# A graph attention layer: constants in one transfer, ten early adjacency pieces instead of six, another order of the first masks

**Profile.** The page is one execution under the profiler, slowest core; times in us unless marked ns, Lnnn a source line. Parts: engine busy times, 40 slices in busy tenths (PEclk is TensorE's granted clock), DMA queues, the critical chain, the costliest instruction groups (busy, mean ns, idle before and its releaser), DMA issues.

```text
span 1709.9 us, 34432 instructions
## 1 busy us (share of the span) xinstructions
PE 1629.9 (95%) x14113; PEld 1501.4 (88%) x14113; DVE 1257.5 (74%) x2383; ACT 1188.2 (69%) x1514; POOL 70.1 (4%) x169
## 2 busy tenths in 40 slices
PE   5997669999999999999999999999999999999988
PEld 5986668999999999999999999999999999999977
DVE  4579887777787777777777877777777778777642
ACT  1567887777777777777776777777777767777322
POOL 1110000000000000000000000000000000000000
PEclk9998989999999999999999999999999999999999
DMA  7985999889889889888888898988888888888010
GB/s 180 238 229 139 249 246 223 205 199 212 207 192 214 201 207 206 206 205 206 199 211 208 191 214 203 205 208 207 206 203 201 210 211 189 215 201 198 26 38 25
DMA packets 176749, 330.49 MB, mean 193 GB/s; under 512 B 22416, under 2 KB 22608, under 8 KB 174544
## 3 DMA queue, kind: packets, MB, share of 16 engines
q1 hardware_dynamic: 101232, 185.13, 44.3%
q10 hardware_dynamic: 75360, 143.17, 36.9%
HBM read 311.41 MB, written 16.81 MB: 192 GB/s over the span
## 4 chain that ended last, share of the span: by engine, by line
PE 88%; DMA 5%; DVE 3%; ACT 3%; issue 1%; ACTq 0%; SPq 0%; POOL 0%; DVEq 0%
PE acc L763 19%; PE acc L765 19%; PE turn L807 7%; PE turn L809 7%; PE turn L808 7%; PE rowp L820 7%; PE rowp L819 7%; PE rowp L818 7%; DMA adj_ring<-in_adj 4%; PE rowp L709 3%; PE turn L690 2%; PE turn L796 1%; ACT byte_ring L570 1%; PE turn L786 1%; DMA lnc<-in_ln_b 1%; PE turn L787 1%
## 5 line engine op out<-in xcount | busy, mean ns | idle before, releaser
L763 PE MATMUL acc<-uv,edges 128*128 128x195 bf16 x4096 | 739.1, 250 | 27.3 <-DVE edges L1045 17.5
L765 PE MATMUL acc<-uv,signs 128*128 128x195 bf16 x4096 | 736.9, 250 | 0.0
L570 ACT ACTIVATE byte_ring<-adj_ring 128x2048 int8<-128x2048 int32 x250 | 474.6, 1898 | 44.6 <-DMA adj_ring<-in_adj 22.9
L763 PEld LDWEIGHTS acc<-uv,edges 128*128 128x128 fp8e4 x4096 | 406.5, 99 | 91.5 <-issue 65.3
L580 ACT ACTIVATE signs<-srows,sd_tab 128x512 int8<-128x512 f32 x549 | 433.3, 868 | 20.6 <-PE acc L765 20.6
L765 PEld LDWEIGHTS acc<-uv,signs 128*128 128x128 fp8e4 x4096 | 405.0, 99 | 0.8
L611 ACT ACTIVATE m_f<-turn,c 128x256 f32<-128x256 f32 x256 | 121.1, 473 | 363.9 <-PE turn L809 363.8
L807 PE MATMUL turn<-h,w1h 128*128 128x256 f32 x1024 | 302.6, 295 | 3.5 <-DVE h L1141 3.5
L809 PE MATMUL turn<-h,w1l 128*128 128x256 f32 x1024 | 289.1, 282 | 0.0
L808 PE MATMUL turn<-h,w1h 128*128 128x256 f32 x1024 | 289.0, 282 | 0.0
L1146 DVE TENSOR_TENSOR m_l<-m_f,m_h 128x256 fp32r<-128x256 f32 x256 | 107.6, 421 | 182.6 <-ACT m_h L612 182.6
(11 more groups left out here) (121 smaller groups left out, 1484.0 us busy)
## 6 DMA issues: line engine op xcount, KB each, us to landing
adj_ring<-in_adj SPq DMA_DIRECT2D x500, 256.0 KB, 4.2
adj_ring<-in_adj ACTq DMA_DIRECT2D x500, 256.0 KB, 5.3
xnext<-in_x SPq DMA_DIRECT2D x32, 512.0 KB, 7.1
out_rows<-xrows SPq DMA_DIRECT2D x32, 512.0 KB, 6.3
adj_ring<-in_x ACTq DMA_DIRECT2D x18, 256.0 KB, 7.9
srows<-f_src_rows SPq DMA_DIRECT2D x16, 256.0 KB, 6.3
xrows<-in_fc_wT SPq DMA_DIRECT2D x16, 256.0 KB, 7.1
adj_ring<-in_x SPq DMA_DIRECT2D x14, 256.0 KB, 8.0
```

What stands on the lines that cost most here:

```text
L570: act.activation(byte_ring[:, at, :].bitcast(I8), adj_ring[:, slot, :], ACT.Sign, scale=-1.0, bias=0.5)\
L763: pe.matmul(acc[:, s, 0:PART], eb[:, (b // 4) % 2, b % 4, P * s:P * s + P, k], uv[:, c, 0:PART], start=(c == 0), stop=(c == NT - 1), skip_ ...
L765: mm = pe.matmul(acc[:, s, PART:2 * PART], sbm[:, b % CR, P * s:P * s + P, k], uv[:, c, PART:2 * PART], start=False, stop=(c == NT - 1), s ...
```

**Timings so far.**

- time, median of 3: 1712.52 us (1712.17 to 1715.07)
- the profiled execution: 1711.63 us, span 1709.9 us
- TensorE (PE) busy: 1629.9 us, 95%
- VectorE (DVE) busy: 1257.5 us, 74%
- ScalarE (ACT) busy: 1188.2 us, 69%
- chain that ended last: PE 88%, DMA 5%, DVE 3%, ACT 3%, issue 1%
- bytes moved: 330.49 MB, 193 GB/s over the span
- busy in 40 slices of 42.7 us, tenths: PE: 5997669999999999999999999999999999999988
- DVE: 4579887777787777777777877777777778777642
- ACT: 1567887777777777777776777777777767777322
- DMA: 7985999889889889888888898988888888888010

**Task.**

```python
h = layernorm(x, ln1_g, ln1_b)                 # x: 8192 x 512 f32
Wh = h @ W                                     # 512 -> 64
e = (Wh @ a[:64])[:, None] + (Wh @ a[64:])[None, :]
e = where(e >= 0, e, 0.2 * e)
att = softmax(where(adj > 0, e, -9e15), axis=1)  # adj: 8192 x 8192 int32, 268 MB
x = x + (att @ Wh) @ fc_w.T + fc_b
h2 = layernorm(x, ln2_g, ln2_b)
m = gelu(h2 @ fc1_w.T + fc1_b)                 # 512 -> 1024
return x + m @ fc2_w.T + fc2_b                 # 1024 -> 512
```

**Modification.** The seven small inputs become one array `columns` and one transfer into `cst`; the wait for it comes ahead of the first statistics on VectorE, and the sums over the weights ahead of the first transposes on TensorE. `EARLY` goes from 6 to 10, with the further four pieces in `adj_more`, which lies where `w2h` and `w2l` are filled later. Four pieces are issued among the x loads, three behind them, one behind the first MLP weights and two behind the stores of the source rows; ring pieces 10 and 11 follow. All x loads from block 4 on, all early pieces, and pieces 10 and 11 are issued by SyncE. Fewer pieces are made bytes and transposed during the projection (3 and 2 instead of 5 and 5), the others behind it. VectorE makes the first three `uv_rows` ahead of the first masks. `split_fc` moves into the projection loop.

```diff
-    EARLY = 6
-    EARLY_AFTER = {3: 0, 5: 1, 8: 2, 10: 3, 13: 4, 15: 5}
-    EARLY_BYTES = {5: 0, 7: 1, 9: 2, 11: 3, 14: 4}
-    EARLY_TURN = {6: 0, 8: 1, 10: 2, 12: 3, 15: 4}
-    EARLY_SIGNS = {10: 0, 12: 1, 13: 2, 15: 3}
+    EARLY = 10
+    EARLY_AFTER = {6: 0, 10: 1, 13: 2, 15: 3}
+    EARLY_BYTES = {7: 0, 12: 1, 15: 2}
+    EARLY_TURN = {8: 0, 13: 1}
+    EARLY_SIGNS = {10: 0, 11: 1, 13: 2, 14: 3}
...
+            adj_more = prep.enter_context(nc.sbuf_tensor("adj_more", [P, EARLY - 6, 2048], I32))
...
+        cst = sb("cst", [P, KC * F + 4 * KC + HC + 2 * F], F32)
...
-        adj_early = uv[:].rearrange("p t c -> p (t c)").bitcast(I32)[:, 0:2048 * EARLY]\
-            .rearrange("p (s w) -> p s w", s=EARLY)
+        uv_words = uv[:].rearrange("p t c -> p (t c)").bitcast(I32)
+
+        def adj_early(i):
+
+            return uv_words[:, 2048 * i:2048 * i + 2048] if i < 6 else adj_more[:, i - 6, :]
...
-            def load_xin(b, u):
-
-                for q in (0, 1):
+            def load_xin(b, u, quarters=(0, 2, 1, 3)):
+
+                for q in quarters:
...
-            sp.dma_start(wraw, W.rearrange("(c p) f -> p c f", p=P)).then_inc(const_landed, 16)
-            sp.dma_start(a_bc, a.to_broadcast([P, 2 * F])).then_inc(const_landed, 16)
-            for i, v in enumerate((ln1_g, ln1_b, ln2_g, ln2_b)):
-                sp.dma_start(lnc[:, i, :], v).then_inc(const_landed, 16)
-            for u in range(1, 4):
-                load_xin(u, u)
-            sp.dma_start(b1c[:], fc1_b).then_inc(late_landed, 16)
+            sp.dma_start(cst[:], columns).then_inc(const_landed, 16)
+            for u in range(4):
+                load_xin(u, u, (0, 1))
             for i, v in enumerate((fc_b, fc2_b)):
                 sp.dma_start(biases[:, i, :], v.to_broadcast([P, D])).then_inc(late_landed, 16)
             for h in range(2):
                 sp.dma_start(fcs[F * h:F * h + F, :], fc_wT).then_inc(late_landed, 16)
-            load_early(0)
             for b in range(4, NBL):
                 sp.wait_ge(x_turned, 4 * b - 12)
                 load_xin(b, b % 4)
                 if b in EARLY_AFTER:
                     load_early(EARLY_AFTER[b])
-                if b == 9:
+                if b == 8:
 
                     sp.wait_ge(wh_ready, 4)
                     sp.dma_start(*s_rows_of(0, 0, 4)).then_inc(first_s_stored, 16)
+                if b == 10:
                     sp.wait_ge(first_s_stored, 16)
                     load_srows(0)
-            for i in range(EARLY, EARLY + RING):
-                sp.wait_ge(x_turned, 4 * (12 + i % RING) + 4)
-                load_piece(0, i)
+            for i in range(4, 7):
+                load_early(i)
 
             def load_w(j):
 
@@ -332,9 +332,16 @@
             sp.wait_ge(x_turned, 60)
             for j in range(4):
                 load_w(j)
+            load_early(7)
             sp.wait_ge(wh_ready, NBL)
             for q in range(4):
                 sp.dma_start(*s_rows_of(q, 0 if q else 4, 16)).then_inc(s_stored, 16)
+            for i in range(8, EARLY):
+                load_early(i)
+            for i in range(EARLY, EARLY + RING):
+                load_piece(0, i, (0, 2, 1, 3))
+            sp.wait_ge(s_stored, 64)
+            sp.dma_start(snat, s_dram.rearrange("a (t p) -> (a t) p", p=P)).then_inc(s_landed, 16)
...
-                if not (last and j >= 8):
+                if not (last and j >= 8 or n == 0 and j + 8 < EARLY + RING):
...
-            load_xin(0, 0, quarters=(0, 2, 1, 3))
-            for u in range(1, 4):
+            for u in range(4):
                 load_xin(u, u)
-            load_early(0)
...
-                    if b in EARLY_BYTES and k in (0, 2):
-                        early_bytes(EARLY_BYTES[b], k // 2)
+                    if b in EARLY_BYTES:
+                        early_bytes(EARLY_BYTES[b], k, 4)
                     if b in EARLY_SIGNS and k in (1, 3):
...
-                if b + 4 < NBL:
-                    load_xin(b + 4, u)
-                    if b + 4 in EARLY_AFTER:
-                        load_early(EARLY_AFTER[b + 4])
-                if b in (12, 13):
-                    load_piece(0, EARLY + b - 12)
 
             for b in range(NBL):
-                piece(b, b % 4)
-            early_bytes(5, 0)
-            early_bytes(5, 1)
+                piece(b)
 
...
+                if 16 * n + i < EARLY:
+                    early_bytes(i, 0, 1)
+                    return
...
+            early_bytes(3, 0, 1)
             parts(0)
-            to_bytes(0, 6)
+            early_bytes(4, 0, 1)
             parts(1)
-            to_bytes(0, 7)
+            early_bytes(5, 0, 1)
...
             pe.wait_ge(const_made, 2)
+            weight_sums()
             pe.wait_ge(xin_landed[0], 64)
             turn_x(0, 0, 0)
             turn_x(0, 0, 1)
-            weight_sums()
+            pe.wait_ge(prep_step, 12)
...
-            stats(0, 0, 0)
             dve.wait_ge(const_made, 2)
-            dve.wait_ge(const_landed, CONSTS)
+            dve.wait_ge(const_landed, 16)
...
+            stats(0, 0, 0)
             stats(1, 0, 1)
-            split_fc()
...
+                if b == 1:
+                    split_fc()
...
+            turn_piece(0, 2)
+            dve.wait_ge(exps_done, 1)
+
+            uv_rows(0, 0)
+            uv_rows(0, 1)
+            turn_piece(0, 3)
+            uv_rows(0, 2)
             masks(0, 0)
-            dve.wait_ge(exps_done, 1)
-
-            uv_rows(0, 0)
             masks(0, 1)
-            uv_rows(0, 1)
-            turn_piece(0, 5)
-            uv_rows(0, 2)
             uv_rows(1, 0)
             masks(0, 2)
             uv_rows(1, 1)
             masks(0, 3)
             uv_rows(1, 2)
+            turn_piece(0, 4)
+            turn_piece(0, 5)
...
```

More of the change, by code:

```diff
@@ L62, in wait, with gat_layer @@
         self.eng.wait_ge(self.sem, self.n)
-def gat_layer(nc, x, adj, W, a, fc_wT, fc_b, ln1_g, ln1_b, ln2_g, ln2_b, fc1_wT, fc1_b, fc2_wT, fc2_b, out):
+def gat_layer(nc, x, adj, columns, fc_wT, fc_b, fc1_wT, fc2_wT, fc2_b, out):
     N, D = x.shape
-    F = W.shape[1]
+    F = fc_wT.shape[0]
     HID = fc1_wT.shape[1]
@@ L114, in gat_layer @@
         h2 = sb("h2", [P, 2, 2, KC, 256], F32R)
+        w2h = sb("w2h", [P, HC, D], F32R)
+        w2l = sb("w2l", [P, HC, D], F32R)
         w1l = sb("w1l", [P, KC, HID], F32R)
@@ L117, in gat_layer @@
         w1h = sb("w1h", [P, KC, HID], F32R)
-        w2h = sb("w2h", [P, HC, D], F32R)
-        w2l = sb("w2l", [P, HC, D], F32R)
         fch = sb("fch", [P, D], F32R)
@@ L144, in gat_layer @@
         c1 = sb("c1", [P, HC], F32)
-        b1c = sb("b1c", [P, HC], F32)
-        lnc = sb("lnc", [P, 4, KC], F32)
+        cst = sb("cst", [P, KC * F + 4 * KC + HC + 2 * F], F32)
         stat = sb("stat", [P, 4, 6], F32)
@@ L168, in gat_layer @@
         ]
-        adj_early = uv[:].rearrange("p t c -> p (t c)").bitcast(I32)[:, 0:2048 * EARLY]\
-            .rearrange("p (s w) -> p s w", s=EARLY)
+        uv_words = uv[:].rearrange("p t c -> p (t c)").bitcast(I32)
+        def adj_early(i):
+            return uv_words[:, 2048 * i:2048 * i + 2048] if i < 6 else adj_more[:, i - 6, :]
         wx = m_f[:, :, :].rearrange("p a b -> p (a b)")[:, 0:KC * 66].rearrange("p (c f) -> p c f", c=KC)
-        wraw = srows[:, 0, 0:KC * F].rearrange("p (c f) -> p c f", c=KC)
+        wraw = cst[:, 0:KC * F].rearrange("p (c f) -> p c f", c=KC)
+        lnc = cst[:, KC * F:KC * F + 4 * KC].rearrange("p (i c) -> p i c", i=4)
+        b1c = cst[:, KC * F + 4 * KC:KC * F + 4 * KC + HC]
+        a_bc = cst[:, KC * F + 4 * KC + HC:]
         wprod = srows[:, 0, 256:512].rearrange("p (c f) -> p c f", c=KC)
-        a_bc = srows[:, 1, 0:2 * F]
         crow = srows[:, 1, 128:194]
@@ L256, in gat_layer @@
         c1_ready = sem("c1_ready")
-        CONSTS = 16 * 6
         block = ctx.enter_context(nc.Block())
@@ L277, in load_early, with load_piece @@
             def load_early(i):
-                for q, rows in adj_quarters(0, i, (0, 1)):
-                    sp.dma_start(adj_early[Q * q:Q * q + Q, i, :].rearrange("r (g c) -> r g c", g=4), rows)\
+                for q, rows in adj_quarters(0, i, (0, 2, 1, 3)):
+                    sp.dma_start(adj_early(i)[Q * q:Q * q + Q, :].rearrange("r (g c) -> r g c", g=4), rows)\
                       .then_inc(early_landed[i], 16)
-            def load_piece(n, i):
-                for q, rows in adj_quarters(n, i, (0, 1)):
+            def load_piece(n, i, quarters=(0, 1)):
+                for q, rows in adj_quarters(n, i, quarters):
                     sp.dma_start(adj_ring[Q * q:Q * q + Q, i % RING, :].rearrange("r (g c) -> r g c", g=4), rows)\
@@ L371, in _ @@
                 ahead(0, j)
-                if j == 1:
-                    sp.wait_ge(s_stored, 64)
-                    sp.dma_start(snat, s_dram.rearrange("a (t p) -> (a t) p", p=P)).then_inc(s_landed, 16)
                 if j:
@@ L463, in _, with load_xin @@
```

(48 more changed lines are left out.)

**Forecast.** The prediction took TensorE to bound the main loop from 300 us on, untouched; ahead of it, 11 us at the start and 7 inside the projection, largely kept, plus a little from the DMA hole made 20 us: 1692.5 us, range 1678 to 1704.

**Outcome.** The changed kernel takes 1700.77 us (median of 4, 1698.38 to 1702.37) against 1712.49 us. The profiled execution took 1702.37 us, the longest of the four, with a span of 1700.4 us, 9.5 us under the span before.

A forecast was written before the change was run, and what follows sets the result against it.

The forecast's parts named there:

- the 7 us inside the projection: Projection: with two instead of four adjacency pieces ahead of x block 11, 7 of the 9.51 us wait for x go.
- the little that the filled hole should add: First iterations: four more buffered 1 MB pieces fill most of the DMA hole, adding a little to 18 us, 20 in all.
- The start, forecast 11 us: Before the projection: one constant transfer lands near 6 us, moving the projection's start from 26.4 to about 15 us: 11 us.
- Largely kept: After the projection: most of the 18 us survives, though VectorE gets two more transposes ahead of its first slot.
- the 18 us: End of the projection: near 103 us, 18 us earlier, from the earlier start and the shorter wait for x.
- The later hole: DMA queues: the ring of two stays full until ScalarE reaches piece 10 in the fifth slot; some 8 us idle return.
- The rival in the forecast: x loads: one queue runs slower than TensorE projects, first slot some 4 us later, 1717 us; chance of over 0.2% slower 0.05.

**Why the prediction was right in sign and range, and too large.**

The forecast was 1692.5 us, 20 us less, in a range of 1678 to 1704; measured were 1700.8 us, 11.7 us less. The main cause of the gain is the start: one constant transfer and the weights prepared ahead of everything else. With this alone in the kernel before, the time was 1702.5 us against 1712.7; with all the rest and the old start it was 1712.2 us. That the loop from 300 us on is untouched was right too: from the end of iteration 1 it takes 1404.7 us before and 1404.6 us after. The forecast is too large by two terms, the 7 us inside the projection and the little that the filled hole should add. That the total still lay in the range is due to the range, 26 us wide, as much as to the mechanism.

**The start, forecast 11 us: right.** The constants landed at 5.2 us instead of 17.9 us, and the projection began at 14.9 instead of 26.4 us: 11.5 us. The gain stayed on the path to the end: 10.2 us of it in the kernel with the start alone.

**Seven microseconds inside the projection, taken from a 9.51 us link of the chain: wrong.** The forecast took the link as a wait for x behind adjacency pieces in the same queues. It is the time from issue to landing of half an x block, and TensorE was busy with the blocks ahead of it for all of the 9.51 us. Nor was a piece the main thing that made it late. SyncE had stored 2 KB of source rows and waited 10 us for that store before it issued anything more, while ScalarE had issued its half of the same block at 67.93 us (start, us, what, kernel before):

```profile
63.61 0.42 SPq L319 DMA_DIRECT2D f_src_rows<-sd_tab  x1
67.93 0.79 ACTq L467 DMA_DIRECT2D xrows<-in_x  x2
73.83 0.34 SPq L291 DMA_DIRECT2D srows<-f_src_rows  x1
74.21 0.89 SPq L267 DMA_DIRECT2D xrows<-in_x  x2
```

What TensorE really waited in the projection before is in the list of waits, 26 to 122 us:

```profile
PE turn L690 <- DVE sd_tab L967: 3.0, 1, 3.0
PE rowp L709 <- ACT xT L500: 1.2, 1, 1.2
```

That is 4.2 us. Behind the longer wait TensorE did 34 matmuls and transposes from 90 to 95 us, at a granted clock of 0.66, and 48 in the next 5 us, which costs another 1.5 us (estimate). So some 6 us were to be had. The changed kernel puts x blocks between the store and the wait for it, so that SyncE no longer stands still. But a later link is 15.72 us long, and the waits come to 3.2 us:

```profile
PE turn L682 <- DVE sd_tab L958: 3.2, 2, 2.1
```

After the wait the granted clock was 0.50 from 100 to 105 us, the 1.2 GHz level, and 27 matmuls and transposes ran there instead of the 49 of the next 5 us. The projection lasted 95.9 us against 95.1 us. The clock fell behind a stretch (95 to 100 us) in which TensorE was busy for 2.93 of 5 us. The Trainium skill, "TensorE: Matmul & The Clock Gate", Part 1, has the array drop to 1.2 GHz when it idles and return to 2.4 GHz under load; the trace agrees.

What kept x late in the changed kernel is the single queue. With ScalarE issuing half of x and of the pieces among it again, and all else as changed, TensorE never waited for x, the granted clock was 1.00 from 40 to 100 us, and the projection ended at 107.5 instead of 110.8 us, in 92.7 us. So fewer pieces among x, without SyncE's wait and with both engines, did save some us there, and the single queue gave them away again. These are single profiles, and the projection scatters by some us from one to the next.

**"Largely kept": partly wrong.** Between the last block of Wh and the mask of slot 4, 36.2 us pass instead of 32.1. Fewer pieces are made bytes and transposed during the projection, and ScalarE and VectorE make up for it where VectorE is busy for 9.2 to 9.9 of 10 us. With the conversions of before in the changed kernel the stage took 32.8 us. But more pieces then stood ahead of x, SyncE again waited for its store, here for 15.8 us, the projection ended 5.6 us later, and the kernel took 1704.9 us.

**The filled hole in the DMA, forecast to add a little to the 18 us: wrong.** The forecast took idle DMA for time that the first iterations pay for. The hole closed, and no gain is seen from it: the ten pieces, the single queue and the new order, with the old start, made 1712.2 us against 1712.7. In that sum the stage from the last block of Wh to slot 4, which takes in the moved conversions, is 5.1 us longer, and the projection ended 3.1 us earlier, so a cleaner pair is the new start with six pieces and the new start with ten pieces and the conversions of before. From the last block of Wh to the first sum of iteration 1 they took 182.6 and 182.9 us, although the DMA moved 150 GB/s in one and 167 GB/s in the other from 110 to 180 us. Two reasons offer themselves.

The first is that the bytes gained there were lost elsewhere. Two stretches of the kernel with the new start alone (six early pieces), and then of the changed one; the last column is GB/s:

```profile
0.00:110.00 110.00, 97.89 (x779) 96.22 (x779) 70.45 (x204) 53.53 (x84) 20.62 (x40) 0.98 0.98 251
...
0.00:180.00 180.00, 149.76 (x1223) 142.17 (x1224) 134.96 (x307) 108.88 (x140) 21.00 (x41) 0.93 0.84 212
```

```profile
0.00:110.00 110.00, 97.47 (x780) 96.69 (x780) 68.92 (x201) 51.57 (x86) 20.79 (x40) 0.97 0.97 226
...
0.00:180.00 180.00, 148.96 (x1201) 142.27 (x1202) 135.00 (x307) 108.42 (x142) 21.17 (x41) 0.91 0.90 210
```

By 110 us that is 251 x 110 = 27.6 MB against 24.9 MB; by 180 us, the hole filled in one and not in the other, it is 38.2 and 37.8 MB. The later hole, which the forecast put at 8 us, was 12.5 us of idle DMA (shares 0.35 and 0.40 from 140 to 160 us). One queue for x also moves less than two, 234 against 250 GB/s from 40 to 100 us, but that isn't the whole of it: with both engines issuing x the bytes by 180 us are 213 x 180 = 38.3 MB, again the same. That kernel took 1696.1 us against 1715.0 for the kernel before on its chip, a ratio of 0.9891 where the changed kernel has 0.9924; with twelve pieces the same step from one issuing engine to two was worth 9.8 us. The rival in the forecast, one queue being slower, was thus real in kind, but too small to undo the start. The Trainium skill, "DMA: Bandwidth & Descriptors", section "Issuing engines are not separate DMA queues", says that issuing from several engines saves only the sequencer's time. By that rule nothing but SyncE's issuing time, 41.6 and 28.2 of these 60 us, would set the two apart, and busy engines would move the same; they differ here in GB/s at an equal busy share of 1.03, and the measurement decides.

The second, read from the kernel and the marks and not tested by itself, is that a lead in fetched pieces can't be kept in this kernel. Each early buffer is used once, and from then on the ring of two is refilled at the pace of the slots. From the mask of slot 4 to that of slot 13 VectorE and ScalarE have little room: they are busy for 36.5 and 35.9 of 39.2 us in the changed kernel, and for 36.6 and 35.9 of 40.8 us before. There the filled hole shows its 1.7 us. From slot 13 to the end of the iteration each piece is waited for again, with the same lead of two, 20.4 us against 20.7. With twelve early pieces and one queue the kernel took 1707.3 us, and its hole came back at 160 to 175 us, but TensorE also waited for a load of source rows that took 15.15 us, so this doesn't settle it. That a longer ring, rather than more buffers used once, would help is argued and wasn't tried.

**What to carry to other kernels.**

A DMA link in the chain of waits is a time from issue to landing; before counting it as a gain, look up how long the consumer itself was idle, and what its issuing engine did before it issued: here it stood waiting for its own small store. Idle DMA ahead of a stage with full queues is, by the argument above, worth its bytes only if the bytes can be stored until they are needed and the stage between is not paced by another engine: ask how many pieces of lead are left when the full queues begin. Test a bundle by its parts, as here one part was the whole gain and the others cancelled, one of them (the single queue) being a loss that could be taken out.

**What the hardware showed that was not expected.**

- The last of six small constant transfers landed at 17.9 us, one of 204 KB with all of them at 5.2 us. That last one held 2 KB and took 14.7 us from issue to landing among the x loads.
- With x from one issuing engine the DMA moved 228 to 234 GB/s from 40 to 100 us in three runs, from two 250 to 255 GB/s in three, at shares of 1.00 to 1.03. Two fall out of this: the kernel before, with two engines, had 239, and the run with the conversions of before, with one, 225 at a share of 0.96. Why two move more is open.
- A small transfer behind megabytes in one queue waits for them: the load of 32 KB of source rows took 15.15 us behind six pieces of 1 MB, 14.1 us behind four in the changed kernel, and 3.6 us in the kernel before. The store of 2 KB of them, for which SyncE stood still, took 10.2 us before and 15.8 us with all of x in SyncE's queue.
- TensorE starts the projection at 2.46 us for 128 rows and goes over to 1.28 us at a time that scatters: 12.6 us after its start before, 15.0 us in the changed kernel, 7.7 and 17.5 us in two profiles with two queues. It is not idle in the meantime, and the clock column says 1.00.
